# Residual rows added on TensorE, first scores opened before their row maximum, and norms turned through a diagonal of inverse deviations

**Profiler page.** The page is one execution under the profiler, slowest core; times in us unless marked ns, Lnnn a source line. Parts: engine busy times, 40 slices in busy tenths (PEclk is TensorE's granted clock), DMA queues, the critical chain, the costliest instruction groups (busy, mean ns, idle before and its releaser), DMA issues.

```text
span 427.3 us, 7688 instructions; the slowest of 8 cores (423.0 to 427.3 us)
## 1 busy us (share of the span) xinstructions
PE 386.1 (90%) x2899; PEld 271.4 (64%) x2899; DVE 283.6 (66%) x733; ACT 194.7 (46%) x405; POOL 220.8 (52%) x246
## 2 busy tenths in 40 slices
PE   2699899999899889999999999999999956998887
PEld 1378799998754543678886455688875322774444
DVE  3878999888877866655535523755446489955463
ACT  3534555542538735366561443466643262123521
POOL 5675887889570021053443989844343149943000
PEclk9989999999999999999999999999999995999999
DMA  7656965400000000998300000000004000037000
GB/s 172 168 171 176 239 191 162 147 3 0 2 0 2 0 2 0 357 351 274 138 2 1 2 2 0 2 2 2 0 2 161 1 0 0 2 121 273 2 1 5
DMA packets 5798, 33.45 MB, mean 78 GB/s; under 512 B 1233, under 2 KB 2050, under 8 KB 4994
## 3 DMA queue, kind: packets, MB, share of 16 engines
q1 hardware_dynamic: 5024, 32.85, 24.6%
q10 hardware_dynamic: 738, 0.13, 0.2%
HBM read 32.83 MB, written 0.03 MB: 77 GB/s over the span
## 4 chain that ended last, share of the span: by engine, by line
PE 58%; DVE 23%; ACT 8%; DMA 6%; issue 3%; ACTq 1%; SPq 0%; DVEq 0%
PE banks L244 6%; PE banks L878 5%; PE banks L810 4%; DVE room L2704 4%; PE banks L851 3%; DVE room L2694 3%; DMA room<-in_ctx_T 3%; PE banks L1677 3%; PE banks L1693 3%; PE banks L1697 3%; PE banks L1694 2%; PE banks L1678 2%; PE banks L1679 2%; PE banks L1656 2%; PE banks L1972 2%
## 5 line engine op out<-in xcount | busy, mean ns | idle before, releaser
L244 PE MATMUL banks<-ctx_hi 128*128 128x512 bf16 x400 | 102.3, 387 | 6.4 <-DVE room L2704 5.9
L1486 POOL TENSOR_TENSOR room<-room 128x768 bf16<-128x768 f32 (+1 forms) x24 | 40.6, 1692 | 63.6 <-ACT room L1527 35.3
L244 PEld LDWEIGHTS banks<-ctx_hi 128*128 128x128 bf16 x400 | 38.4, 103 | 44.7 <-DVE room L2704 6.7
L1550 DVE TENSOR_REDUCE room<-banks 128x1 f32<-128x512 f32 x64 | 34.8, 584 | 20.7 <-PE banks L1656 20.1
L1526 ACT ACTIVATE room<-banks 128x768 bf16<-128x768 f32 (+1 forms) x32 | 27.7, 865 | 27.9 <-PE banks L1679 26.5
L810 PE MATMUL banks<-room 97*128 97x128 f32 x208 | 27.9, 286 | 4.1 <-DMA room<-room 1.8
L810 PEld LDWEIGHTS banks<-room 97*128 97x128 f32 x208 | 26.1, 197 | 7.4 <-issue 4.4
L1677 PE MATMUL banks<-room,ctxT_hi 97*128 97x256 bf16 x104 | 28.5, 274 | 0.0
L506 POOL TENSOR_TENSOR room<-room 128x1792 f32<-128x1792 f32 x7 | 23.5, 3357 | 9.5 <-ACT room L700 9.5
L1678 PE MATMUL banks<-room,ctxT_hi 96*128 96x256 bf16 x104 | 28.4, 273 | 0.0
L1679 PE MATMUL banks<-room,ctxT_lo 96*128 96x256 bf16 x104 | 28.1, 270 | 0.0
(11 more groups left out here) (595 smaller groups left out, 885.1 us busy)
## 6 DMA issues: line engine op xcount, KB each, us to landing
room<-in_moe SPq DMA_DIRECT2D x1, 6144.0 KB, 28.9
room<-in_ctx_rows SPq DMA_DIRECT2D x9, 637.0 KB, 5.9
room<-in_ctx_T SPq DMA_DIRECT2D x8, 624.0 KB, 7.8
room<-in_moe SPq DMA_DIRECT2D x1, 4100.0 KB, 15.4
room<-in_l1s SPq DMA_DIRECT2D x1, 2048.0 KB, 10.0
room<-in_l1x SPq DMA_DIRECT2D x1, 1920.0 KB, 12.7
room<-in_l2x SPq DMA_DIRECT2D x1, 1920.0 KB, 34.9
room<-in_moe_b SPq DMA_DIRECT2D x1, 1024.0 KB, 7.0
```

Of the source, the lines that this page charges most:

```text
L244: g.nc.tensor.matmul(g.ps[:, bank, :], rows[:, 0:P], rows[:, 0:BANK], start=True, stop=True)
L1486: eng.tensor_tensor(pl[k % 3][:, 0:n, :], pf[k % 2][:, 0:n, :], ph[k % 3][:, 0:n, :], ALU.subtract).then_inc(sem, 1)
L1550: v.tensor_reduce(pm[:, u // 4, u % 4:u % 4 + 1], unit_bank(b, u)[:, 0:n], AX.X, ALU.max).then_inc(f["x_red"].sem, 1)
```

**Timings so far.**

| what | value |
|---|---|
| time, median of 3 runs | 429.88 us (429.13 to 429.94) |
| the profiled execution: its own time, its span | 429.07 us, 427.3 us |
| spans of the eight cores | 423.0 to 427.3 us |
| mean granted TensorE clock of the cores | 0.983 to 0.988 |
| busy: PE (TensorE), DVE (VectorE), ACT (ScalarE), POOL (GpSimd) | 90%, 66%, 46%, 52% |
| unused products (L244), all | 400, together 102.3 us, 387 ns each |
| reductions of the bounds (L1550), all | 64, together 34.8 us, 584 ns each |
| chain that ended last, by engine | PE 58%, DVE 23%, ACT 8%, DMA 6% |

**Computes.**

```python
x = x + L0_xattn(ctx, norm(x), mask, ...)      # three layers of level 0
x = x + L0_attn(norm(x), ...)
x = x + L0_ffn(norm(x), ...)
x = x + L1_xattn(norm(x), ctx, Wq, Wk, Wv, Wo, bo)   # 16 heads, 1601 keys of width 96
x = x + L1_attn(norm(x), ...)
x = x + L1_ffn(norm(x), ...)
x = x + L2_xattn(norm(x), ctx, ...)            # the same form as L1_xattn
x = x + L2_attn(norm(x), ...)
x = x + L2_ffn(norm(x), ...)
x = x + L3_xattn(norm(x), ctx, ...)
x = x + L3_attn(norm(x), ...)
x = x + L3_ffn(norm(x), ...)

def norm(x):   # over the 128 features, no gain, no shift
    return (x - x.mean(-1)) / sqrt(x.var(-1) + 1e-5)

def xattn(x, cond, ...):                       # L1_xattn and L2_xattn
    q, k, v = x @ Wq, cond @ Wk, cond @ Wv
    attn = softmax(q k^T * scale)              # by head
    return (attn @ v) @ Wo + bo
```

**Patch.**

1. The last product of six layers (layers 3, 4, 5, 7, 8 and 11, counted from 1) accumulates in PSUM on top of `g.xo`, which TensorE brings there by a product with the identity. The next norm reads these rows from PSUM, and VectorE copies them to `g.xo` while ScalarE works. The addition on VectorE is gone.
2. In seven norms VectorE only subtracts the mean. ScalarE writes the inverse deviations on a diagonal of 64 x 64 by a third instruction, and TensorE multiplies the centred rows by it in place of the transpose.
3. In the two cross attentions the first group of scores of the first block is opened before the maximum is known, and closed by four products that add the row of the maximum. For this the bounds of the first block alternate between two banks in place of four, and the `fill` products among them are gone.
4. The last `low_half` of these layers is VectorE's, and was GpSimd's.

The counts of `fill` behind a layer's last product are as before.

```diff
@@ layernorm
+        if tail is not None:
+            e.wait_ge(tail.ready.sem, tail.ready(1))
         for t in range(nt):
             i = v.bn_stats(st[:, 6 * t:6 * t + 6], src[:, t, :])
...
+        if tail is not None:
+            v.tensor_copy(g.xo, src[:, 0, :])
+        if spread:
+            e.wait_ge(f["ln_var"].sem, f["ln_var"](1))
+            i = v.tensor_scalar(out_rows[:, 0, :], src[:, 0, :], mv[:, 0:1], None, ALU.subtract)
+        else:
+            e.wait_ge(f["ln_std"].sem, f["ln_std"](1))
...
-        nc.scalar.activation(rstd, sd, ACT.Exp, scale=-0.5).then_inc(f["ln_std"].sem, 1)
+        if spread:
+            g.link["act"](nc.scalar.activation(rstd, sd, ACT.Exp, scale=-0.5))
+            nc.scalar.activation(g.spread, g.ident[0:S, 0:S], ACT.Copy, scale=rstd).then_inc(f["ln_std"].sem, 1)
...
         e.wait_ge(f["ln_rows"].sem, f["ln_rows"](1))
+        if spread:
+            e.wait_ge(f["ln_std"].sem, f["ln_std"](1))
+            i = nc.tensor.matmul(T, out_rows[:, 0, :], g.spread, start=True, stop=True)
...
+def residual(g, out):
+    return g.nc.tensor.matmul(out, g.ident[0:S, 0:S], g.xo, start=True, stop=False)
@@ layer_l0_quant_ffn (the same form in the other layers)
-        v.tensor_tensor(g.xo, g.xo, g.ps[0:S, 7, 0:D], ALU.add).then_inc(f["x_done"].sem, 1)
...
+        residual(g, g.ps[0:S, 7, 0:D])
         e.wait_ge(f["f0_yT"].sem, f["f0_yT"](1))
-        m.transpose(g.ps[0:S, 7, 0:D], yT, g.ident).then_inc(f["f0_back"].sem, 1)
+        m.matmul(g.ps[0:S, 7, 0:D], yT, g.ident, start=False, stop=True).then_inc(f["f0_back"].sem, 1)
         fill(g, 8, 1)
@@ cross_attention
-        return g.ps[:, u % 4, :] if b == 0 else g.ps[:, 4 + u % 2, :]
+        return g.ps[:, 2 + u % 2, :] if b == 0 else g.ps[:, 4 + u % 2, :]
...
-        return k % NCG == 1
+        return k % NCG == 1 or k == NG - 1
...
+        def opened(i):
+            q, c = slice(0, BLK), CG[0][i]
+            kk = slice(KP * c, KP * c + KP)
+            o = S_[0][0:KP, i, :]
+            if i % 2 == 0:
+                t.matmul(g.ps[:, i // 2, :], g.max_row[0:DC, :], g.cT_hi[0:DC, 0:BANK], start=True, stop=False)
+            t.matmul(o, g.cT_hi[0:DC, kk], qh[0:DC, q], start=False, stop=False)
+            t.matmul(o, g.cT_hi[0:DC, kk], ql[0:DC, q], start=False, stop=False)
+            t.matmul(o, g.cT_lo[0:DC, kk], qh[0:DC, q], start=False, stop=False)
+        def closed():
+            e.wait_ge(f["x_mrow"].sem, f["x_mrow"](1))
+            for i in range(len(CG[0])):
+                d = t.matmul(S_[0][0:KP, i, :], g.max_row[0:DC + 1, :], qh[0:DC + 1, 0:BLK], start=False, stop=i % 2 == 1)
+            d.then_inc(f["x_s"].sem, 1)
...
         queries_to_keys(0)
         fill(g, 2, 7)
         e.wait_ge(f["x_qh"].sem, f["x_qh"](1))
-        units(0, range(0, 4))
-        fill(g, 2, 7)
+        units(0, range(0, 2))
         queries(range(HB // 2, HB + 1))
-        fill(g, 1, 7)
-        units(0, range(4, 6))
+        units(0, range(2, 3))
+        e.wait_ge(f["x_ql"].sem, f["x_ql"](1))
+        opened(0)
+        units(0, range(3, 4))
         queries(range(HB + 1, PAIRS)).then_inc(f["x_q1"].sem, 1)
-        fill(g, 2, 7)
-        units(0, range(6, NU))
+        units(0, range(4, 5))
+        opened(1)
+        units(0, range(5, 6))
+        opened(2)
+        units(0, range(6, 7))
         queries_to_keys(1)
+        units(0, range(7, NU))
+        opened(3)
         fill(g, 2, 7)
         max_T(0)
```

More of the change, by code:

```diff
@@ L232, in pool_late @@
         ln(p.tensor_copy(g.kmask, g.k8))
+        ln(p.memset(g.max_row, 0.0))
+        ln(p.memset(g.max_row[DC:DC + 1, :], 1.0))
         p.tensor_scalar(g.kmask, g.kmask, -1.0, -NEG, ALU.add, ALU.mult).then_inc(f["late_consts"].sem, 1)
@@ L248, in table, with layernorm @@
     g.nc.scalar.preload_act_table_set(name)
-def layernorm(g, src, out_rows, rows=P, nt=1, out_T=None, gain=None, shift=None, twice=False, bank=7, bank_at=0, between=nothing, again=False):
+def layernorm(g, src, out_rows, rows=P, nt=1, out_T=None, gain=None, shift=None, twice=False, bank=7, bank_at=0, between=nothing, again=False, tail=None, spread=False):
     nc = g.nc
@@ L262, in dve @@
         ln, v = g.link["dve"], nc.vector
+        if tail is not None:
+            e.wait_ge(tail.ready.sem, tail.ready(1))
         for t in range(nt):
             i = v.bn_stats(st[:, 6 * t:6 * t + 6], src[:, t, :])
-        ln(i)
+        if tail is None:
+            ln(i)
+        else:
+            i.then_inc(tail.done.sem, 1)
+            e.wait_ge(tail.done.sem, tail.done(1))
         for t in range(nt):
@@ L268, in dve @@
         i.then_inc(f["ln_var"].sem, 1)
-        e.wait_ge(f["ln_std"].sem, f["ln_std"](1))
-        for t in range(nt):
+        if tail is not None:
[3 more added lines that the diff above has]
+            i = v.tensor_scalar(out_rows[:, 0, :], src[:, 0, :], mv[:, 0:1], None, ALU.subtract)
+        else:
+            e.wait_ge(f["ln_std"].sem, f["ln_std"](1))
+        for t in range(0 if spread else nt):
             i = v.tensor_scalar(out_rows[:, t, :], src[:, t, :], mv[:, 2 * t:2 * t + 1], rstd[:, t:t + 1], ALU.subtract, ALU.mult)
@@ L292, in act @@
         g.link["act"](nc.scalar.activation(sd, var, ACT.Ln, bias=bias, scale=scale))
-        nc.scalar.activation(rstd, sd, ACT.Exp, scale=-0.5).then_inc(f["ln_std"].sem, 1)
+        if spread:
+            g.link["act"](nc.scalar.activation(rstd, sd, ACT.Exp, scale=-0.5))
+            nc.scalar.activation(g.spread, g.ident[0:S, 0:S], ACT.Copy, scale=rstd).then_inc(f["ln_std"].sem, 1)
+        else:
+            nc.scalar.activation(rstd, sd, ACT.Exp, scale=-0.5).then_inc(f["ln_std"].sem, 1)
     def pe(e):
@@ L303, in layernorm, with own_layernorm, __init__, own_rows @@
     return dict(dve=dve, act=act, pe=pe, ready=f["ln_ready"], rows=f["ln_rows"])
-def own_layernorm(g, twice=False):
-    return layernorm(g, g.xo[:, None, :], g.xn[:, None, :], rows=S, out_T=g.xnT if twice else g.xnT[:, 0:S], twice=twice)
+def own_layernorm(g, twice=False, spread=True):
+    src, tail = own_rows(g)
+    return layernorm(g, src, g.xn[:, None, :], rows=S, out_T=g.xnT if twice else g.xnT[:, 0:S], twice=twice, tail=tail, spread=spread)
+class Tail:
+    def __init__(self, rows, ready, done):
+        self.rows, self.ready, self.done = rows, ready, done
+def own_rows(g):
+    tail, g.tail = g.tail, None
+    return (g.xo if tail is None else tail.rows)[:, None, :], tail
+def residual(g, out):
+    return g.nc.tensor.matmul(out, g.ident[0:S, 0:S], g.xo, start=True, stop=False)
 GROUPS = [range(0, 8), range(8, NCH + 1)]
@@ L328, in layer_l0_cross @@
     nc = g.nc
+    g.tail = None
     tmp = late = g.early()
@@ L1267, in layer_l0_quant_ffn @@
     M_pe, M_act = first_products(g, "l1x", (3, 7), f["f0_M"], f["f0_M_sb"])
+    g.tail = Tail(g.ps[0:S, 7, 0:D], f["f0_back"], f["x_done"])
     gmx = global_max(g, amax, P, one, 5)
@@ L1313, in dve @@
         v.tensor_scalar(yT, g.ps[:, 0, 0:S], sdn, None, ALU.mult).then_inc(f["f0_yT"].sem, 1)
-        e.wait_ge(f["f0_back"].sem, f["f0_back"](1))
         e.wait_ge(g.setup["late_consts"].sem, g.setup["late_consts"](1))
-        v.tensor_tensor(g.xo, g.xo, g.ps[0:S, 7, 0:D], ALU.add).then_inc(f["x_done"].sem, 1)
-        e.wait_ge(f["x_done"].sem, f["x_done"](1))
     def act(e):
@@ L1445, in cross_attention @@
     NU = 4 * UB
-    f = flags(g, x_qh=3, x_ql=3, x_unit=NU * NBLK, x_red=NU * NBLK, x_m=NBLK, x_mT=NBLK, x_mrow=NBLK, x_s=NG, x_ph=NG, x_pf=NG, x_pl_pool=NG - NBLK, x_pl_dve=NBLK,
-              x_pv=NG, x_O=NBLK, x_out=NBLK, x_oT=NBLK, x_y=NBLK, x_added=NBLK - 1, x_done=1)
-    f = steps(g, f, products="x_qk0 x_q1 x_qk1 x_qk2 x_z", dve_step="x_bias", act_step="x_qT1")
+    f = flags(g, x_qh=3, x_ql=3, x_unit=NU * NBLK, x_red=NU * NBLK, x_m=NBLK, x_mT=NBLK, x_mrow=NBLK, x_s=NG, x_ph=NG, x_pf=NG, x_pl_pool=NG - NBLK - 1, x_pl_dve=NBLK + 1,
+              x_pv=NG, x_O=NBLK, x_out=NBLK, x_oT=NBLK, x_y=NBLK - 1, x_added=NBLK - 1, x_done=1)
+    f = steps(g, f, products="x_qk0 x_q1 x_qk1 x_qk2 x_z x_last", dve_step="x_bias", act_step="x_qT1")
+    Y_LAST = g.ps[0:S, 3, 0:D]
+    g.tail = Tail(Y_LAST, f["x_last"], f["x_done"])
     S_ = [g.ps[:, 2 * i:2 * i + 2, :].rearrange("p a (c n) -> p (a c) n", n=BLK) for i in range(2)]
@@ L1573, in add_out @@
         def add_out(b):
-            done = f["x_added"] if b < NBLK - 1 else f["x_done"]
             e.wait_ge(f["x_y"].sem, f["x_y"](b + 1))
@@ L1577, in add_out @@
                 e.wait_ge(f["x_added"].sem, f["x_added"](b))
-            v.tensor_tensor(g.xo, g.xo, Y, ALU.add).then_inc(done.sem, 1)
+            v.tensor_tensor(g.xo, g.xo, Y, ALU.add).then_inc(f["x_added"].sem, 1)
         q_low(0)
@@ L1595, in dve @@
                 row_max(b + 1)
-            if by_dve(k):
+            if j == 1:
                 low_half(v, e, k)
@@ L1601, in dve @@
                 norm(b - 1)
+        low_half(v, e, NG - 1)
         add_out(NBLK - 2)
@@ L1604, in dve @@
         norm(NBLK - 1)
```

(38 more changed lines are left out.)

**Effect.** New time over old: 1.0055, so slower.

The changed kernel takes 431.9 us (median of 11 runs, 429.88 to 435.5), the one before 429.94 us in the same session (11 runs, 429.13 to 431.58). The ratio is 1.0055, with a 95% interval of 1.0032 to 1.0078: slower by about 2.4 us. A gain of 2.9 us had been forecast.

What follows compares the result with a forecast made beforehand. Bound: one chain of short dependent steps, TensorE's unused products included, not engine throughput. Norms and tails 1.55 us, scores 1.5 us and low halves 0.1 us sum to 3.1 us, 2.9 us kept: 427.0 us, between 425.7 and 428.7 us.

Steps and rivals of the forecast that it cites:

- a gain of 1.55 us: All norms and layer tails: 0.4 + four times 0.1 + 0.3 + 0.3 + 0.15 us gained.
- for the rest 1.6 us: Both cross attentions: 1.5 us gained from opened scores net of bounds, plus 0.1 us from the last low halves.
- Adding on TensorE takes 0.31 us off VectorE at each of six ends of layers: Ends of six layers: moving the addition to TensorE removes a VectorE step, 0.28 us and 0.31 us to the next instruction.
- a way to the other side: TensorE's in-order queue starves reductions over 1 us per cross attention, residual product delays last products: 431 us; slower's chance 0.03.
- second self attention (layer 8), where 0.3 us had been forecast: End of the second self attention: 0.3 us gained, since no transpose follows at once.
- The diagonal gains about 0.1 us per norm: Norms: a third ScalarE step, put at 0.25 us, replaces 0.34 us of normed rows, gaining about 0.1 us.
- At the seventh, ahead of the second cross attention, 0.3 us had been forecast: Norm ahead of the second cross attention: diagonal gains 0.3 us, as the replaced VectorE step took longer there.
- Behind the cross attentions and three other layers the fills cut the gain to 0.1 us: Norms there: nine fills stay, their end already within about 0.1 us of the transpose, cutting 0.4 us to 0.1 us.
- Its last term, 0.15 us: Last summand, 0.15 us, in the 1.55 us for all norms and tails; the forecast ties it to no place.
- The opened scores give 0.9 us, less 0.1 to 0.2 us for the bounds: Each cross attention: four products replace twelve before the first exponential; bounds make VectorE's reductions wait; net 0.75 us gained.
- The last low half adds under 0.1 us: Each cross attention: last low half on VectorE gains under 0.1 us, TensorE being busy nearly until then.

**Why the prediction was wrong.**

The forecast was 427.0 us (425.7 to 428.7 us), a gain of 2.9 us; the changed kernel took 431.9 us, 0.55% more than before, an outcome that had been given a chance of 0.03. The main cause: two parts of the change, the additions on TensorE and the diagonals, put float32 products of two TensorE instructions each into the serial chain of most layers, while what they took off VectorE was mostly hidden behind TensorE's unused products (fills). In the stages from the third layer on the additions on TensorE cost 1.19 us (what putting them back alone gave) and the diagonals 0.92 us (likewise), while the opened scores with the last low half gained 0.68 us (what they did alone). That makes +1.43 us, and the traces show +1.46 us, from 273.69 to 275.15 us. For additions and diagonals together a gain of 1.55 us had been forecast and 2.11 us were lost; for the rest 1.6 us had been forecast.

**"Adding on TensorE takes 0.31 us off VectorE at each of six ends of layers."** The addition did go. That the product with the identity costs time was named only as a way to the other side (431 us, together with bounds delayed by over 1 us in each cross attention, which did not happen). In the traces it is two instructions that hold TensorE 0.36 us, in a queue that runs in order, and in five of the six layers right ahead of the last product when that could have started. In the self attention of level 3 the last product starts 0.57 us behind the copy that it waits for, in place of 0.28 us. In layer 3, where a one-instruction transpose became a two-instruction product as well, the step lost 0.49 us for the 0.31 us saved. In the second self attention (layer 8), where 0.3 us had been forecast because no transpose follows at once, the last product came 0.23 us later and the normed rows, now read from PSUM, took 0.40 us in place of 0.34 us: the stage takes 16.11 us with the addition on TensorE and 16.12 us without. Only in the self attention of level 1 did the product with the identity cost nothing, as TensorE was waiting for VectorE's copy while it ran. This is the step that failed first: the price of the replacement was left at zero.

**"The diagonal gains about 0.1 us per norm."** Two sizes were wrong. ScalarE's write of the 64 x 64 diagonal takes 0.35 us, not the 0.25 us worked out from a one-column Exp, so that ahead of the first cross attention the turn (the product that turns the normed rows, a transpose before) started 1.06 us behind the Ln and the transpose 1.05 us behind it: no gain. And a float32 product is two instructions where a float32 transpose is one: from its start to the copy of its result 0.54 us in place of 0.37 us. With the plain norms put back alone, six norms were shorter by 0.14 to 0.16 us. At the seventh, ahead of the second cross attention, 0.3 us had been forecast and 0.03 us came: beside a GpSimd instruction the subtraction lasted 0.97 us, while the normed rows had taken 0.53 us before.

The Trainium skill bears on this in "TensorE: Matmul & The Clock Gate" (Terms), which says that the transpose mode is four times faster for FP32, and in "FP8 and Floating Point Precision" (TensorE Precision Notes), which gives true FP32 four passes through the array. The traces agree that the transpose is the cheaper of the two, but with one record against two and 0.20 against 0.37 us from its start to the next product, a factor below 2 at 64 x 64; the measurement decides.

**"Behind the cross attentions and three other layers the fills cut the gain to 0.1 us."** The mechanism was right, the result still too good. (Nine fills stand behind four last products, those of the two cross attentions and of the self attentions of levels 1 and 3, and the sum counts four; the words had one too many. Its last term, 0.15 us, is given no source.) In layer 11 nine unused products hold the turn 2.41 to 2.43 us behind the last product with and without the addition, so nothing was gained. With seven in place of nine in four layers, each of these four stages was shorter by 0.32 us (two fills hold TensorE 0.43 us), which shows that they, and not the norm, had been waited for. A fifth stage got 0.29 us longer by it, as the subtraction of its norm then lasted 1.28 us beside a GpSimd instruction, in place of 0.97 us.

**"The opened scores give 0.9 us, less 0.1 to 0.2 us for the bounds."** Right in direction, wrong in size. From the last reduction of the bounds to the first exponential the time fell from 2.56 to 1.82 us, 0.74 us. But the last reduction came 0.57 us later: VectorE had waited 0.58 us for one bound behind queries and opened products in TensorE's queue, and 0.17 us before the change, and its eight reductions took 0.15 us more. The mis-sized term is the bounds': 0.57 us, not 0.1 to 0.2 us. With two banks in place of four TensorE makes a bound only when the last but one has been reduced, so that it came to the fifth one late. What was left was 0.17 us per cross attention, and with the scores closed as before each got longer by exactly that.

**"The last low half adds under 0.1 us."** From the last exponentials to the last reciprocal of the layer 0.12 us were gained, from 4.06 to 3.94 us, in each cross attention.

What stays open: the measured difference is 2.4 us (1.4 to 3.4 us by its interval), the stages give 1.46 us. Averaged over all cores and executions, the cores' spans were 427.6 us changed (11 executions) and 425.9 us before (42 executions of the later sessions), 1.7 us apart, and the slowest core stood 3.5 us above that mean changed and 3.1 us before. So about 0.3 us of the rest lies outside the stages, 0.4 us in how far the slowest core is from the mean, and what is left is within the interval. The additions put back alone show the same surplus: by the two ratios to the kernel before 2.8 us less than the changed kernel, by the stages 1.19 us. In 4 of 11 executions of the changed kernel the time was 435 us, and in each the longest core had a mean granted clock of 0.971; the kernel before stayed under 433.2 us in the 53 executions kept for its medians. In the profiled execution of the changed kernel the clock fell in the last layer of core 1, which took 3.0 us longer there. The columns are the busy us and instructions of the engines, the granted clock, and DMA; core 1 first, then core 0 in the same stretch:

```profile
414.00:422.00 8.00, 8.00 (x47) 4.69 (x45) 2.93 (x8) 1.69 (x4) 0.00 (x0) 0.57 0.01 2
```

```profile
414.00:422.00 8.00, 6.74 (x59) 4.08 (x61) 5.43 (x18) 3.17 (x7) 0.00 (x0) 1.00 0.01 2
```

A clock of 0.57 there means that TensorE ran at 1.2 GHz for most of the stretch and at 2.4 GHz for the rest. Just ahead of the fall it had waited 0.63 and 0.71 us for VectorE and ScalarE and then worked at full rate. Whether the change makes these stretches more frequent was not settled. In the profiled executions one stands in the last layer on 4 of 32 cores of the kernels that add on TensorE (the changed one, and those with plain norms and with seven fills) and on none of 24 of the others, but an execution with the additions back on VectorE took 435.7 us with one core at 0.972 too, and in the last session single cores of the kernel before showed mean clocks down to 0.964 without such a loss of time. Two small differences have no shown cause either: layers 8 and 9 are 0.10 us shorter in the changed kernel and in every variant, the opened scores alone among them (so that 0.10 of their 0.68 us has no shown cause), by a gap on VectorE between a reciprocal and the next step; and layer 12 is 0.19 us longer in each variant that adds on TensorE (0.19 of the additions' 1.19 us), by a gap on VectorE between two steps that followed each other directly before (changed kernel):

```profile
408.65 0.17 DVE L2947 TENSOR_TENSOR room<-banks,room 128x8 f32<-128x8 f32 x1 [0.55 <-PE banks L2890]
409.05 0.16 DVE L2948 TENSOR_REDUCE room<-room 128x1 f32<-128x8 f32 x1 [0.22 <-DVE room L2947]
```

**What to carry to other kernels.**

Moving a step to an engine that looks free costs what that engine's queue adds on the serial chain: price the replacement in the row's own form (a float32 product, not a float32 transpose) and check that it does not stand right ahead of the instruction that everything waits for; in the one layer where TensorE was waiting anyway the same product cost nothing. Where filler work of fixed length stands behind a product, shortening the chain beside it gives nothing until the filler is cut to the new length. And work moved into a phase in which two engines alternate on two buffers must fit into the slack of one buffer, which is found bound by bound and not over the whole phase.

**What the runs showed of the hardware that was not expected.**

- A float32 product of 64 or 128 columns is recorded as two instructions and lasts 0.40 to 0.43 us, a float32 transpose of a 64 x 128 tile as one, 0.24 to 0.28 us. The next product starts 0.33 to 0.37 us and 0.17 to 0.20 us behind them.
- A ScalarE Copy of 64 x 64 with a scale per row took 0.35 us, against 0.20 us for an Exp of one column.
- VectorE's subtraction took 0.28 us from SBUF, 0.33 us from PSUM, and 0.97 to 1.28 us from SBUF with a GpSimd instruction of 1.27 us running. In the longest case it ended at 260.17 us, 0.08 us behind the end of the GpSimd instruction that had started first. The Trainium skill says in "SBUF — State Buffer" (Who interferes with whom) that a VectorE instruction in a mode with two ports, which a `tensor_scalar` can enter, shares a port pair with GpSimd, and that the later of the two fully blocks. These rows agree in their times; the mode itself stands in no row.
